# Stencil, GroupNorm and 1x1 convolution: quadrant tiles for one product, channel sums on TensorE, fills and weights on ScalarE

**Trace summary.** One profiled execution on the slowest core, in us unless ns is written; L12 is line 12 of the kernel. 1 busy time (PEld: TensorE's weight loads), 2 busy tenths in 40 slices (PEclk: granted clock), 3 DMA queues, 4 the chain that ended last, 5 costly groups with the idle time before them and its releaser, 6 DMA issues.

```text
span 1418.5 us, 15616 instructions
## 1 busy us (share of the span) xinstructions
PE 1383.2 (98%) x5932; PEld 422.3 (30%) x5932; DVE 1369.1 (97%) x791; ACT 1321.1 (93%) x1570; POOL 0.2 (0%) x4
## 2 busy tenths in 40 slices
PE   4999999999999999999999999999999999999997
PEld 1323233232322323233232322323232232332322
DVE  5899999999999999999999999999999999999995
ACT  6999999999999999999999999999999999999664
POOL 0000000000000000000000000000000000000000
PEclk8899999999999999999999999999999999999999
DMA  9777788788788788888788889788888888975334
GB/s 400 322 310 275 302 283 328 289 312 309 289 312 331 271 324 286 319 290 338 283 290 314 309 292 340 271 314 284 302 310 305 324 291 283 355 297 239 152 136 181
DMA packets 39531, 417.04 MB, mean 294 GB/s; under 512 B 4384, under 2 KB 4640, under 8 KB 6688
## 3 DMA queue, kind: packets, MB, share of 16 engines
q1 hardware_dynamic: 21024, 211.56, 43.4%
q10 hardware_dynamic: 18432, 204.48, 35.2%
HBM read 211.55 MB, written 204.47 MB: 293 GB/s over the span
## 4 chain that ended last, share of the span: by engine, by line
DVE 62%; issue 23%; PE 11%; DMA 2%; DVEq 0%; SPq 0%; ACT 0%
DVE z L434 27%; DVE q L424 25%; DVE z L441 5%; PE ps L551 2%; PE ps L561 2%; PE ps L556 2%; DMA ring<-x_dram 2%; PE ps L566 2%; PE ps L552 2%; DVE q L422 1%; DVE q L414 0%; DVE pairs L353 0%; DVE edges L372 0%; DVE z L314 0%; DVE wts L382 0%
## 5 line engine op out<-in xcount | busy, mean ns | idle before, releaser
L441 DVE SCALAR_TENSOR_TENSOR z<-ring,z 128x3104 f32<-128x3104 f32 x128 | 434.1, 3392 | 3.8
L434 DVE TENSOR_TENSOR z<-q 128x3104 f32<-128x3104 f32 x128 | 434.2, 3392 | 3.3
L424 DVE TENSOR_TENSOR q<-ring 128x3112 f32<-128x3112 f32 (+1 forms) x128 | 424.9, 3319 | 0.0
L225 ACT COPY ps<-ring 128x1536 f32<-128x1536 f32 x256 | 374.1, 1461 | 22.3 <-ACT ring L236 0.4
L236 ACT ACTIVATE ring<-ps,bias 128x1024 f32<-128x1024 f32 x256 | 284.7, 1112 | 48.6 <-PE ps L552 28.6
L561 PE MATMUL ps<-z,wts 64*128 64x512 f32 x512 | 289.6, 644 | 0.0
L562 PE MATMUL ps<-z,wts 64*128 64x512 f32 x512 | 289.6, 644 | 0.0
L551 PE MATMUL ps<-z,wts 128*128 128x512 f32 x512 | 282.0, 631 | 5.1 <-DVE z L319 3.6
L556 PE MATMUL ps<-z,wts 64*64 64x512 f32 x1024 | 277.7, 618 | 0.0
L552 PE MATMUL ps<-z,wts 128*128 128x512 f32 x512 | 262.4, 593 | 0.0
L484 PE MATMUL xsum<-ring,const 64*64 64x512 f32 x960 | 262.0, 622 | 0.0
(11 more groups left out here) (65 smaller groups left out, 585.1 us busy)
## 6 DMA issues: line engine op xcount, KB each, us to landing
ring<-x_dram SPq DMA_DIRECT2D x128, 1560.0 KB, 8.9
out_dram<-ring ACTq DMA_DIRECT2D x128, 1560.0 KB, 9.1
edges<-x_dram SPq DMA_DIRECT2D x15, 390.0 KB, 10.0
const<-consts_dram SPq DMA_DIRECT2D x1, 673.0 KB, 13.9
edges<-x_dram SPq DMA_DIRECT2D x2, 195.0 KB, 18.2
```

Of the source, the lines that this page charges most:

```text
L225: act.copy(ps[:, p % 2, :, :].rearrange("p t (r c) -> p t r c", c=W), rows).then_inc(seeded, 1)
L424: dve.tensor_tensor(q_rows(s, 1, whole)[:, :, 1:ROW], rows_of(img, r, whole)[:, :, 1:ROW], rows_of(img, r + 1, whole)[:, :, 0:ROW - 1], AL ...
L434: dve.tensor_tensor(z[:, g % 2, :, 1:ROW - 1], q_rows(s, 0, SUB)[:, :, 1:ROW - 1], q_rows(s, 1, SUB)[:, :, 2:ROW], ALU.add).then_inc(s_rea ...
L441: dve.scalar_tensor_tensor(out=zs, in0=rows_of(img, SUB * s, SUB)[:, :, 1:ROW - 1], scalar=5.0, in1=zs, op0=ALU.mult, op1=ALU.subtract).th ...
```

**Timings so far.**

| What | us |
|---|---|
| median of 3 runs (1420.14 to 1420.5) | 1420.4 |
| profiled execution: its time / its span | 1420.29 / 1418.5 |
| TensorE (PE) busy | 1383.2 (98%) |
| VectorE (DVE) busy | 1369.1 (97%) |
| ScalarE (ACT) busy | 1321.1 (93%) |
| of DVE: L424, L434, L441, the three stencil passes | 424.9, 434.2, 434.1 |
| of DVE: L335, L365, L372, L381, L382 together (10.4 + 4.4 + 4.6 + 5.0 + 5.6) | 30.0 |
| of ACT: L214, sum of stream b, 120 instructions | 126.4 |
| of PE: L494, visits of the bottom half's sums, four for each of 15 images | 64.3 |
| DVE period of a group (L434 at 748.07 to 758.23 for L441) | 10.16 |
| PE period of a group with no visit (first product at 742.08 to 751.92) | 9.84 |

**Task.**

```python
# x: (16, 192, 128, 128) float32
def _gn(v, G=32, eps=1e-5):               # mean and variance over 6 channels x 128 x 128
    ...
    return ((g - m) / jnp.sqrt(s + eps)).reshape(v.shape)

def _L0_conv_ref(x, merge_w, merge_b):
    lap = jnp.array([[0, -1, 0], [-1, 4, -1], [0, -1, 0]])
    edges = lax.conv_general_dilated(x, lap_k, ..., padding=((1, 1), (1, 1)), feature_group_count=c)
    out = x + edges
    y = lax.conv_general_dilated(out, merge_w, ...)    # 1x1, 192 -> 192 channels
    return y + merge_b[None, :, None, None]

x = x + _L0_conv_ref(_gn(x), L0_conv_merge_w, L0_conv_merge_b)
```

**Change tried.** The product from b to a is made in four 64x64 tiles rather than two of 64x128. The sums of stream b move from ScalarE to TensorE, in visits that take two groups of one stream (`sum_two`), single or in pairs, at the half groups j = 2, 6, 8 and 10 and between two products; with them go the visits of the bottom half that stood at j = 1, 4, 8 and 11. For the first image `sum_first` takes the sums of b, which VectorE reduced before. The filling of the ring's sides, of the row below, and the scaling of the weights move from VectorE to ScalarE.

```diff
@@ TensorE
-            def sum_bottom(img, n):
+            def sum_two(img, stream, *chunks):
                 for k in range(4):
-                    c, h = 2 * n + k // 2, k % 2
+                    c, h = chunks[k // 2], k % 2
                     landed(pe, SUBS * img + c)
-                    pe.matmul(xsum[SEL * k:SEL * (k + 1), :], const[:, CONST_SEL],
-                              data(img, SUB * c + PAIR * h, PAIR)[:, 1], start=False, stop=False,
+                    pe.matmul(xsum[SEL * k:SEL * (k + 1), :], const[:, CONST_SEL if stream == 1 else CONST_SEL_B],
+                              data(img, SUB * c + PAIR * h, PAIR)[:, stream], start=False, stop=False,
                               skip_group_check=True)
...
                 def b_to_a():
-                    pe.matmul(top, w_ba[0:CB, :], zt[0:CB, 2], start=False, stop=h == 0, skip_group_check=True)
-                    return pe.matmul(bottom, w_ba[CB:P, :], zt[CB:P, 2], start=False, stop=h == 0,
-                                     skip_group_check=True)
+                    for cols in (slice(0, CB), slice(CB, P)):
+                        pe.matmul(top[cols], w_ba[0:CB, cols], zt[0:CB, 2], start=False, stop=h == 0,
+                                  skip_group_check=True)
+                        op = pe.matmul(bottom[cols], w_ba[CB:P, cols], zt[CB:P, 2], start=False, stop=h == 0,
+                                       skip_group_check=True)
+                    return op
...
                     b_to_a().then_inc(mixed_a, 1)
+                    if img + 1 < B:
+                        for stream_and_chunks in SUMS_AT.get(j, ()):
+                            sum_two(img + 1, *stream_and_chunks)
                     a_to_b().then_inc(mixed_b, 1)
...
-                if img + 1 < B and j in BOTTOM_AT:
-                    sum_bottom(img + 1, BOTTOM_AT.index(j))
@@ schedule of the visits: j: (stream, group, group), ...
-BOTTOM_AT = (1, 4, 8, 11)
+SUMS_AT = {2: ((1, 0, 1), (1, 2, 3)), 6: ((2, 0, 1), (2, 2, 3)), 8: ((1, 4, 5), (2, 4, 5)),
+           10: ((1, 6, 7), (2, 6, 7))}
@@ ScalarE
-                    if img > 0:
-                        op = act.activation(unused[:, 3 * n:4 * n].rearrange("p (r c) -> p r c", c=W),
-                                            rows[:, 2], ACT.Identity, accum_out=mine[:, 1])
...
+            def fill_sides(img):
+                act.wait_ge(mean_ready, img + 1)
...
+                    act.activation(pads[:, :, 0:2], pads[:, :, 0:2], ACT.Identity, bias=mean[:, 0:1])
+                    op = act.activation(pads[:, :, 2], pads[:, :, 2], ACT.Identity, bias=mean[:, 2:3])
...
+            def fill_below(img):
...
+                act.activation(row[:, 1], row[:, 1], ACT.Identity, bias=mean[:, 1:2])
+                act.activation(row[CB:P, 2], row[CB:P, 2], ACT.Identity, bias=mean[CB:P, 2:3]).then_inc(below_ready, 1)
+            def scale_weights(img):
...
+                act.wait_ge(rstd_ready, img + 1)
+                w = wts[:, img % 2, :]
+                act.activation(w[:, 0:C], const[:, 0:C], ACT.Copy, scale=rstd[:, 0:1])
+                act.activation(w[:, C:MIX], const[:, C + CB:CONST_MIX], ACT.Copy,
+                               scale=rstd[:, 1:2]).then_inc(weights_ready, 1)
...
                 if j == 13 and img + 1 < B:
                     deviation(img + 1)
+                    fill_sides(img + 1)
+                if j == 14 and img + 1 < B:
+                    scale_weights(img + 1)
+                if j == 0:
+                    fill_below(img)
@@ VectorE
-                fill_sides(img)
...
-                dve.tensor_scalar(row[:, 1], row[:, 1], mean[:, 1:2], None, ALU.add)
...
-                dve.tensor_scalar(row[CB:P, 2], row[CB:P, 2], mean[CB:P, 2:3], None, ALU.add).then_inc(pads_ready, 1)
...
-                dve.tensor_scalar(w[:, 0:C], const[:, 0:C], rstd[:, 0:1], None, ALU.mult)
-                dve.tensor_scalar(w[:, C:MIX], const[:, C + CB:CONST_MIX], rstd[:, 1:2], None,
-                                  ALU.mult).then_inc(weights_ready, 1)
```

More of the change, by code:

```diff
@@ L53 @@
 CONST_SEL_TOP = slice(SELECTIONS, SELECTIONS + SEL_TOP)
-CONST_BIAS = slice(SELECTIONS + SEL_TOP, SELECTIONS + SEL_TOP + 2)
-CONSTS = SELECTIONS + SEL_TOP + 2
+CONST_SEL_B = slice(SELECTIONS + SEL_TOP, SELECTIONS + SEL_TOP + SEL)
+CONST_BIAS = slice(SELECTIONS + SEL_TOP + SEL, SELECTIONS + SEL_TOP + SEL + 2)
+CONSTS = SELECTIONS + SEL_TOP + SEL + 2
 STEPS = 2 * SUBS
@@ L117, in conv_preact_kernel @@
         statistics_ready = sem("statistics_ready")
-        first_sums_ready = sem("first_sums_ready")
         xsum_ready = sem("xsum_ready")
@@ L132, in conv_preact_kernel @@
         pads_ready = sem("pads_ready")
+        below_ready = sem("below_ready")
+        partials_cleared = sem("partials_cleared")
+        rstd_ready = sem("rstd_ready")
         q_ready = sem("q_ready")
@@ L265, in deviation @@
                 act.activation(std, neg_var, ACT.Sqrt, scale=-1.0).then_inc(std_ready, 1)
+            def fill_sides(img):
+                act.wait_ge(mean_ready, img + 1)
+                first = SUB
+                while first < HALF:
+                    p0 = at(img, first)
+                    count = min(HALF - first, RING - p0)
+                    pads = ring_rows[:, p0:p0 + count, :].rearrange("p r (t c) -> p r t c",
+                                                                    c=BLOCK)[:, :, :, 0:BLOCK:W + 1]
+                    act.activation(pads[:, :, 0:2], pads[:, :, 0:2], ACT.Identity, bias=mean[:, 0:1])
+                    op = act.activation(pads[:, :, 2], pads[:, :, 2], ACT.Identity, bias=mean[:, 2:3])
+                    first += count
+                op.then_inc(pads_ready, 1)
+            def fill_below(img):
+                act.wait_ge(mean_ready, img + 1)
+                if img == 0:
+                    act.wait_ge(first_below_loaded, 16)
+                else:
+                    act.wait_ge(edges_loaded[img % 2], 16 * (img // 2 + 1))
+                row = edges[:, img % 2, ROW:].rearrange("p (t c) -> p t c", c=BLOCK)
+                act.activation(row[:, 1], row[:, 1], ACT.Identity, bias=mean[:, 1:2])
+                act.activation(row[CB:P, 2], row[CB:P, 2], ACT.Identity, bias=mean[CB:P, 2:3]).then_inc(below_ready, 1)
+            def scale_weights(img):
+                if img == 0:
+                    act.wait_ge(consts_loaded, 16)
+                act.wait_ge(rstd_ready, img + 1)
[3 more added lines that the diff above has]
+                               scale=rstd[:, 1:2]).then_inc(weights_ready, 1)
             for k in range(STEPS):
@@ L273, in _ @@
             deviation(0)
+            fill_sides(0)
+            scale_weights(0)
             for k in range(EARLY):
@@ L325, in correct_first_q @@
                 dve.tensor_tensor(left, left, mean[:, :], ALU.add).then_inc(first_q_corrected, 1)
[L327 to L343, removed]
             def means(img):
@@ L363, in scales @@
                 dve.reciprocal(rstd0, std).then_inc(step, 1)
-                row = below(img)
-                dve.tensor_scalar(row[:, 1], row[:, 1], mean[:, 1:2], None, ALU.add)
-                dve.wait_ge(step, 4 * img + 1)
+                dve.wait_ge(step, 3 * img + 1)
                 for n in range(2):
@@ L371, in scales @@
                 op.then_inc(step, 1)
-                dve.tensor_scalar(row[CB:P, 2], row[CB:P, 2], mean[CB:P, 2:3], None, ALU.add).then_inc(pads_ready, 1)
-                dve.wait_ge(step, 4 * img + 2)
+                dve.wait_ge(step, 3 * img + 2)
                 dve.tensor_scalar(newton_factor, newton, 0.5, 1.5, ALU.mult, ALU.add).then_inc(step, 1)
                 correct_first_q(img)
-                dve.wait_ge(step, 4 * img + 3)
-                dve.tensor_tensor(rstd, newton_factor, rstd0, ALU.mult).then_inc(step, 1)
-                dve.wait_ge(step, 4 * img + 4)
+                dve.wait_ge(step, 3 * img + 3)
+                dve.tensor_tensor(rstd, newton_factor, rstd0, ALU.mult).then_inc(rstd_ready, 1)
+                dve.wait_ge(rstd_ready, img + 1)
                 dve.tensor_tensor(mean_rstd, mean[:, 1:3], rstd, ALU.mult).then_inc(mean_rstd_ready, 1)
-                w = wts[:, img % 2, :]
-                dve.tensor_scalar(w[:, 0:C], const[:, 0:C], rstd[:, 0:1], None, ALU.mult)
-                dve.tensor_scalar(w[:, C:MIX], const[:, C + CB:CONST_MIX], rstd[:, 1:2], None,
-                                  ALU.mult).then_inc(weights_ready, 1)
             def total_bias(img):
@@ L420, in neighbours @@
                     whole = SUB - 1
+                    if s == SUBS - 1:
+                        dve.wait_ge(below_ready, img + 1)
                     below = edges[:, img % 2, ROW:] if s == SUBS - 1 else rows_of(img, r + SUB, 1)[:, 0]
@@ L442, in stencil @@
                                          op0=ALU.mult, op1=ALU.subtract).then_inc(z_ready if s else first_z_ready, 1)
[L444 to L452, removed]
```

(17 more changed lines are left out.)

**Effect.** Change in run time: -1.0%.

The changed kernel took 1405.5 us (median of 4 runs, 1404.4 to 1407.3) against 1420.45 for the kernel before: a ratio of 0.9896, 95% interval 0.9879 to 0.9914, 15 us faster. The profiled execution took 1404.44 us, with a span of 1402.7.

A forecast was written before the change was run, and what follows sets the result against it. VectorE and TensorE were taken to bound the kernel together, with TensorE setting the period after the change. From 1420 us, about 5 came off for TensorE's sum and 4 for the start and end: 1411, range 1392 to 1434.

The forecast's parts named there:

- Two engines bound the kernel together, and neither can become much faster alone: Steady state: VectorE runs back to back, 10.16 us a group; TensorE needs 9.84, about 1 more with a visit.
- A change of shape less in each half group saves 0.2 us, 51 us in all: TensorE, b to a beside b to b: 64x64 tiles save about 0.2 us in each of 256 half groups.
- The visits cost 7.8 us an image instead of 4.7, 3.1 more: TensorE's sums: eight visits in four pairs instead of four visits, 3.1 us more an image, 46 us over 15.
- So TensorE's sum is about -5 us: TensorE over the run: 51 us saved by tiles, 46 us added by visits; it then sets the period.
- About 4 us more at the start and the end: Start, and last image without sums: a few us gained from VectorE, 4 us in the sum.
- VectorE's relief of 30.0 us caps the gain at 1390: VectorE loses fills, edge rows and weights, 30.0 us over the run, capping the gain at about 30 us, or 1390.
- The slow side, 1460, if four tiles save nothing over two: TensorE's b to a passes still take 0.53 us, so it pays the visits' 46 us: about 1460; slower 0.24.

**Why the prediction was right, and where its sum was short.**

The main cause of the 15 us: the period of an image fell from 85.6 us, set by VectorE with TensorE 0.4 us behind it, to 84.6 us, now set by TensorE: 1.0 us in each of 14 periods. Two of the moves are shown to be needed for it. Taking the fills and weights off VectorE lowered VectorE's floor to 84.3 us; without it, with tiles and sums alone, the kernel took 1425.2 us. The 64x64 tiles gave TensorE the time to take the sum of stream b; without them the kernel took 1451.4. Neither gained anything alone: the tiles alone measured 1422.9 us and the relief of VectorE alone 1429.7, against 1420.5 before and 1405.5 with all of it. That the sum of stream b had to leave ScalarE as well was argued and is not shown. With the relief alone ScalarE was busy for 196.6 of 200 us, and by that, as an estimate, needed 84.9 us for an image of 86.3: above VectorE's floor of 84.3, but only 0.3 above the 84.6 that was reached.

The forecast was 1411, a gain of 9 us. Its mechanism held and its sum was short, by a term of TensorE's that was too small and one that was missing, less one at the ends that was too large.

- *Two engines bound the kernel together, and neither can become much faster alone.* Right. Before, TensorE was busy for 199.0 of 200 us, and VectorE had no gap but the small ones between its instructions; after, TensorE was busy for 200.0 of 200.

- *A change of shape less in each half group saves 0.2 us, 51 us in all.* Right. After the change the last pass of b to b and the first of b to a took 0.43 and 0.44 us from start to start, the cost of passes within one shape. With the two 64x128 tiles put back, the kernel took 46 us longer and the period grew by 3.15 us, 0.197 us a half group. The Trainium skill says the same of the kind of cost, on the page "TensorEngine Tiling (Array Packing)", section "Key Properties": a change of tiling mode drains the engine, and tiles of one mode run side by side. The trace agrees: passes beside a change take 0.48 to 0.54 us instead of 0.43, and the four 64x64 products start within 0.03 us.

- *The visits cost 7.8 us an image instead of 4.7, 3.1 more.* A little too much: the new pairs took 1.87 us each, four an image, 7.5. By the periods the difference is smaller still: the kernel with the new visits and two tiles needed 87.75 us, TensorE before 85.2, which leaves 2.55 for the visits.

- *So TensorE's sum is about -5 us.* Short, and this is the term that was mis-sized. TensorE's work an image went from 85.2 us (99.5% of 85.6) to 84.6, 0.6 us or about 8 over the run. The other 0.4 us an image, some 6 us, was idle time of TensorE before the change. The forecast had looked at the longest single wait for z, 0.3 us, and not at the total of the waits, and then subtracted only the work from the old time. An engine that was waiting and now sets the period gets back its waits as well.

- *About 4 us more at the start and the end.* Too much, it was 1.8: the first image's reduction of its sums came 0.2 us later than before, the stretch from there to the second image's reduction was 0.4 us shorter, and the time from the last reduction to the end 1.6 us shorter (101.0 against 102.6).

- *VectorE's relief of 30.0 us caps the gain at 1390.* Too generous. The 30.0 us add lengths that overlap (a copy of 0.15 us starts at 720.61, the next at 720.68): at a seam, from the copy of the mean to the third stencil pass, VectorE took 6.3 us before (720.61 to 726.93) and 5.1 after (713.40 to 718.47), 1.25 us, not the 1.88 that 30.0 / 16 gives. Images in which VectorE ran undisturbed, in the run without the visits for b, took 84.3 us, 1.3 under the 85.6 before. The cap was thus near 1400, and the change came within 6 us of it.

- *The slow side, 1460, if four tiles save nothing over two.* It did not come, as the tiles saved 0.197 us a half group. Its price was 9 us too high: the kernel with two tiles and all else as changed, which pays it in full, took 1451.4.

- *Is TensorE now alone on the path?* No, although the chain that ended last is 94% TensorE. Taking some 54 us of its work out (no visits for b) left the time at 1408.9. VectorE is 0.3 us an image behind, and at seams where TensorE then had to wait its clock fell: after a wait of 2.3 us the granted clock stood at 0.50, the lower of its two levels, 1.2 GHz, for more than 4 us, a product took 1.70 instead of 0.86 us, and VectorE waited for it. On the page "TensorE: Matmul & The Clock Gate", Part 1, the Trainium skill calls the throttled state the default, which activity lifts; the trace agrees, with 0.50 after the wait and 1.00 again from 551 us, less than 9 us after the wait had ended.

**What to carry to other kernels.**

Where two engines run without gaps, compare the period that each would need alone, take the larger for each design, and count as gain also the waits that an engine no longer has once it sets the period. Moving work between engines pays only when all of them end up under the old period. Look at neighbouring TensorE products for their shape: here a 64x128 product beside a 64x64 one cost a change of about 0.2 us, which cutting it into 64x64 tiles saved. Read what removing small VectorE instructions is worth from start to start, not from the sum of their lengths (here 1.25 us a seam, not 1.88).

**What was not expected of the hardware.**

TensorE with less to do gave no shorter time: in the run without the visits for b, and with the tiles alone, its mean granted clock was 0.977 and 0.978, against 0.995 and 0.992 in the kernels that kept it busy. A wait of 1.66 us at one seam left the clock at 1.00, and one of 2.32 us at the next was followed by a clock of 0.50. The length of the wait alone did not decide it: with the tiles alone, the clock fell to 0.50 after a wait of 1.30 us at one seam and stayed at 1.00 after one of 1.98 us at another. Nor had it been expected that the same fill costs ScalarE twice what it cost VectorE: 12.4 + 9.9 us against 10.4 for the ring's sides.
